# Attention's constant fills: ahead of the first scores, or beside the first head's steps

### Which function is being tuned?

```python
# cross (layer 0, first part)
Q = (layernorm(x) @ Wq.T + bq)  # heads of width 32; K, V likewise from the 2048 context tokens
scores = einsum('bhqd,bhkd->bhqk', Q, K) / sqrt(32)
attn = einsum('bhqk,bhkd->bhqd', softmax(scores), V)
x = x + attn @ Wo.T + bo
# self (layer 0, second part), beside a mixture of 8 experts
attn = softmax(einsum('bqhd,bkhd->bhqk', q, k) / sqrt(hd))
x = x + einsum('bhqk,bkhd->bqhd', attn, v) + moe_out
# layer 1: 5 sampled keys per query and head (gathered rows), then a sparse expert network
```

### Which lines change?

Before, VectorE filled all four rows of ones and both `oT` tiles ahead of the first maxima. After, the row of the first head is filled when the first head's maxima are done; the rows of the next three heads and the two tiles are filled in the first four steps of head 0, each ahead of that step's maxima. TensorE waits for a head's row at that head's first step, and ScalarE for the two tiles where it first copies into one. The four pieces of `then.prepare` move from head 0 to head 1.

```diff
             def step(j, u, s, left):          # TensorE
                 n = j * HU + u
                 if s == 0:
+                    pe.wait_ge(preset, u + 1)
                     for i in range(2):
                         pe.wait_ge(a_free[i], n * (NA + 1) + (NA + 1))
...
-            pe.wait_ge(preset, HU + 2)
             for a in range(NA + 1):
                 unit(0, 0, a)
...
             def copy_out(j, u):               # ScalarE
                 i = u % 2
                 act.wait_ge(o_full[i], j * 2 + (u // 2 + 1))
+                act.wait_ge(preset, HU + 2)
...
-            act.wait_ge(preset, HU + 2)
             max_row(0, 0)
...
             def step(j, u, s, left):          # VectorE
                 row = s < NK and (1, NA) in units[s]
                 mine = sums.get((j * HU + u, s), ()) if sums else ()
-                if then and j * HU + u == 0 and s < 4:
+                if isinstance(j, int) and j * HU + u == 0 and s < 4:
+                    if s < HU - 1:
+                        ones(s + 1)
+                    else:
+                        for i in range(2):
+                            dve.memset(oT[i][:, :], 0.0).then_inc(preset, 1)
+                if then and j * HU + u == 1 and s < 4:
                     then.prepare(dve, s)
...
-            for u in range(HU):
+            def ones(u):
                 dve.memset(kst[u][96:97, :].bitcast(F32), 1.0).then_inc(preset, 1)
+
             for i in range(2):
                 dve.sem_inc(o_free[i], 1)
-                dve.memset(oT[i][:, :], 0.0).then_inc(preset, 1)
             for a in range(NA + 1):
                 unit(0, 0, a)
+            ones(0)
             for a in range(EARLY):
                 unit(0, 1, a)
```

### What does the profiler show before the change?

The page is one execution under the profiler, slowest core; times in us unless marked ns, Lnnn a source line. Parts: engine busy times, 40 slices in busy tenths (PEclk is TensorE's granted clock), DMA queues, the critical chain, the costliest instruction groups (busy, mean ns, idle before and its releaser), DMA issues. The chain is left out here.

```text
span 3995.1 us, 39407 instructions
## 1 busy us (share of the span) xinstructions
PE 3472.3 (87%) x13568; PEld 1853.4 (46%) x13568; DVE 2311.7 (58%) x3962; ACT 1343.9 (34%) x1694; POOL 1376.1 (34%) x1381
## 2 busy tenths in 40 slices
PE   8999699999899899959999988998949736796976
PEld 6777433333478633333333337784323213343444
DVE  4442465666453365557888847666857844654542
ACT  2111055555420055513555553102515403241332
POOL 1111000000000000016566660775434777777740
PEclk9999799999999999978999998998979968898987
DMA  6554512221241221134344424425325345222210
GB/s 198 156 160 126 114 32 48 48 43 22 84 148 42 67 86 47 28 84 99 85 100 93 86 53 169 139 85 150 93 68 133 101 114 127 75 56 81 53 49 14
DMA packets 337823, 355.08 MB, mean 89 GB/s; under 512 B 207904, under 2 KB 215008, under 8 KB 337264
## 3 DMA queue, kind: packets, MB, share of 16 engines
q1 hardware_dynamic: 269232, 210.17, 20.0%
q0 software_dynamic: 55168, 136.70, 12.6%
q10 hardware_dynamic: 13248, 5.95, 0.6%
HBM read 255.91 MB, written 96.76 MB: 88 GB/s over the span
## 5 line engine op out<-in xcount | busy, mean ns | idle before, releaser
L518 POOL DMA_INDIRECT smp_rows<-table,smp_idx x1280 | 1295.2, 1012 | 1136.6 <-issue 446.2
L1189 DVE TENSOR_REDUCE cross_mx<-cross_ps_a 128x1 f32<-128x512 f32 x1024 | 659.6, 686 | 293.0 <-PE cross_ps_a L1080 284.1
L1159 ACT ACTIVATE cross_p<-cross_ps_b 128x1024 f32<-128x1024 f32 x512 | 524.3, 1024 | 500.6 <-PE cross_ps_b L1104 497.5
L1090 PE MATMUL cross_ps_o<-cross_p,cross_v 128*33 128x512 f32 x2048 | 540.7, 606 | 0.3
L1080 PE MATMUL cross_ps_a<-cross_kst,cross_qst 96*128 96x512 f32 x1024 | 366.2, 435 | 63.7 <-DVE cross_oT L1244 51.5
L1104 PE MATMUL cross_ps_b<-cross_qst,cross_kst 97*128 97x512 f32 x1024 | 372.8, 445 | 4.8 <-PE cross_ps_o L1090 4.8
L1104 PEld LDWEIGHTS cross_ps_b<-cross_qst,cross_kst 97*128 97x128 f32 x1024 | 155.4, 189 | 386.7 <-issue 384.4
L743 POOL IOTA self_pos_i<- 128x640 int32 x1 | 1.6, 1621 | 943.6 <-POOLq L86 943.6
L1080 PEld LDWEIGHTS cross_ps_a<-cross_kst,cross_qst 96*128 96x128 f32 x1024 | 201.5, 197 | 183.8 <-DVE cross_mx L1189 87.2
L1189 DVE TENSOR_REDUCE self_mx<-self_ps_a 128x1 f32<-128x512 f32 x256 | 164.9, 686 | 105.5 <-PE self_ps_a L1080 103.5
L1159 ACT ACTIVATE self_p<-self_ps_b 128x1024 f32<-128x1024 f32 x128 | 131.1, 1024 | 115.0 <-PE self_ps_b L1104 113.4
(11 more groups left out here) (465 smaller groups left out, 5665.7 us busy)
## 6 DMA issues: line engine op xcount, KB each, us to landing
smp_rows<-table,smp_idx POOLq DMA_INDIRECT x1280
table<-proj_kv POOLq DMA_DIRECT2D x32, 512.0 KB, 8.8
cross_kst<-k_hi SPq DMA_DIRECT2D x64, 256.0 KB, 4.9
moe_raw<-in_L_ffn_W_experts SPq DMA_DIRECT2D x16, 1024.0 KB, 5.7
v<-proj_vo POOLq DMA_DIRECT2D x8, 1056.0 KB, 5.8
cross_v<-v SPq DMA_DIRECT2D x32, 264.0 KB, 6.5
proj_x<-in_ctxT SPq DMA_DIRECT2D x8, 1024.0 KB
k_hi<-proj_kh POOLq DMA_DIRECT2D x8, 1024.0 KB, 4.8
```

What stands on the lines that cost most here:

```text
L518: pool.indirect_dma_start(self.rows[u][:, s, :], None, table, bass.IndirectOffsetOnAxis(self.idx[u][:, s:s + 1], 0)).then_inc(self.gathere ...
L1090: mm = pe.matmul(ps_o[u % 2][64 * i:64 * i + V1, :], v[u][:, s if KT == 1 else 2 * s + i, :], p[s % PR][:, i * HALF:(i + 1) * HALF], start ...
L1159: act.activation(p[s % PR][:, :], ps_b[s % 2][:, :], ACT.Exp, scale=SCALE).then_inc(exp_done[s % 2], 1)
L1189: dve.tensor_reduce(mx[:, a, i:i + 1], ps_a[i][:, :], X, ALU.max).then_inc(a_free[i], 1)
```

### How fast was the old version?

| | us | share of the span |
|---|---|---|
| median of the runs | 3990.76 | |
| the profiled execution | 3996.88 | |
| its span | 3995.1 | |
| TensorE busy | 3472.3 | 87% |
| VectorE busy | 2311.7 | 58% |
| ScalarE busy | 1343.9 | 34% |
| GpSimd busy | 1376.1 | 34% |

### Faster or slower?

About level: a run takes 0.47% more time than it did.

The kernel with the change took 4009.67 us (median of 10 runs, 4000.07 to 4016.19) against 3990.51 us for the kernel before (10 runs, 3987.0 to 3997.51). The ratio is 1.0047, with a 95% interval of 1.0038 to 1.0057: slower by 19 us, where 3985 to 3995 us was forecast. The profiled execution took 4009.07 us, with a span of 4006.9 us.

What follows compares the result with a forecast made beforehand. The prediction took TensorE to bound head 0's steps. Its terms, -3.4 - 0.3 + 4.2 + 1.0 - 2.5, summed to -1.0 us, 0.03% of the time: no change, 3990 us expected, between 3985 and 3995.

Steps and rivals of the forecast that it cites:

- The start: Heads of the attention stages: first product released earlier, by the load; 1.7 us won in each cross stage, 0.3 in the last.
- The fills in head 0: Head 0's first four steps, cross stages: moved fills make TensorE's scores wait for a free bank; 2.1 us lost in each.
- The first self stage: First self stage: fills of 0.91 us each and the preparation moved to head 1 cost about 1 us together.
- The preparation: Last two stages: moved one head later, it finds the mask there; about 1 us won in one, 1.5 in the other.
- The way to the other side: Each stage: fill delays passed on at every step, preparation meeting sampling pieces; 2.5 us more each, 4002 us; slower at 0.04.

### Why was the prediction wrong?

The forecast was no change, 3990 us (3985 to 3995); measured were 4009.67 us, 19 us slower. The main cause is that the change puts VectorE's work, the constant fills and the preparation, into steps in which TensorE waits for VectorE's maxima; behind such waits TensorE also ran at 1.2 GHz for longer. Two experiments show where the loss comes from. With the six fills in head 0's steps, and the preparation left there as before, the kernel took 4001.77 us (ratio 1.0026); with the same early starts but the fills done by GpSimd, it took 3987.02 us (ratio 0.9987). The fills' place on VectorE is there 0.39%, about 16 us (9 to 22 by the two intervals). And with the preparation of one stage alone, the first half of batch 1's self attention, left in head 0, the changed kernel took 4000.1 us (ratio 1.0017 against 1.0047), about 12 us less. The two figures don't add up to 19 us and needn't: in the first, fills and preparation share their steps, and in the change they don't. With the fills moved in the cross stages alone the kernel took 3991.93 us (ratio 1.0007, not clear of zero), so most of the loss lies in the self stages.

- *The start: 3.7 us won in all.* Right in kind. From the first load to the first product, the cross stages went from 9.8 to 7.3 us and from 9.8 to 9.0, and the load released the product. That is 3.3 us there, as the sum of 3.4 had it, but not 1.7 in each: the product came 5.1 us after the third transfer of keys was issued in the one and 6.8 in the other, where 5.9 had been taken for both. The agreement of the sums is luck. The three self stages changed by -0.6, +0.1 and +0.7 us, where -0.3 was forecast for the last.

- *The fills in head 0: 2.1 us lost in each cross stage.* Right in mechanism, too small by about a third in one and more than a half in the other: head 0 lost 4.7 and 3.0 us with the change, and 3.7 and 3.0 in another kernel with the same fills there. Two sizes were missing. Each fill costs VectorE 2.24 us in these steps, 1.76 and 0.48 idle ahead of it, so that at full clock a step with one takes 3.12 us in place of 2.10. And TensorE, made to wait at 1.2 GHz, rose to 2.4 GHz later: in the first cross stage's head 0 it waited 1.2 us longer, the mean granted clock was 0.76 in place of 0.84, and 3.5 of the 4.7 us lost were busy time. With the second cross stage's fills moved into later steps, at 2.4 GHz, each still cost 1.0 us. The Trainium skill ("TensorE: Matmul & The Clock Gate", Part 1: The HAM clock gate) says that a hardware monitor sets TensorE's rate by how busy the array has been recently; the later rise behind the wait here, 0.76 in place of 0.84, agrees with that.

- *The first self stage: about 1 us lost.* Too small by half: it lost 1.9 us, 0.6 in head 0 and 1.2 in head 1, to which the preparation moved. With the preparation moved alone it lost 1.3.

- *The preparation: about 2.5 us won in the two halves of batch 1.* This step failed. The prediction saw that the mask's transfer would no longer be awaited. That held: with the preparation moved alone, head 0 of the first half took 8.4 us in place of 10.3. But the sum has nothing for the fills in head 0 of the halves, and with the change that head took 10.1 us, so they took 1.7 us back. And it took the preparation itself, in head 1, to be nearly free in its slots. In the first half it was not: the sum over the mask, 2.29 us, and a piece of VectorE's work for the next layer's sampling, 0.81 us, stood between a head's maxima, TensorE waited 2.2 us there and 1.3 at the row of maxima ahead, and then fell from 2.4 to 1.2 GHz for 10.2 us. That stage's first four heads took 57.3 us in place of 50.3, 7.0 lost where 1 to 1.5 were to be won; with its preparation left in head 0, 52.9 us. With the preparation moved alone the same two waits came with no fall of the clock, and that stage took 52.9 us and the kernel 3992.95 us (ratio 1.0010). That the moved fills bring the fall isn't shown: in the second half it was the kernel with the preparation alone whose clock fell behind its waits (mean grant 0.87), and the change's stayed up (1.00).

- *The way to the other side.* The prediction named slower by 2.5 us in each stage, 4002 us, through fills passed on from step to step and a preparation that meets the sampling pieces, and gave slower 0.04. Both came, and with the clock they reached 4009.67 us. The error was to count each delay once, as idle time of VectorE that was or wasn't there, and not what TensorE's clock does behind it.

What stays open: the two profiled executions, of the kernel before and of the changed one, differ by 11.8 us in span and not by the 19 us of the medians (the one before was 6 us above its median). In this pair the first heads of the five attention stages are 18.7 us longer, the earlier starts of the cross stages give back 3.3, and the rest of the program 3.6. How often the clock falls in the first half in other executions wasn't seen, and the 12 us that its preparation costs by the ratios are more than the 4.4 us of the trace.

### What carries over to other kernels?

Work that is taken off the head of a stage isn't gone: before it is moved between steps, compare it, with the idle time ahead of each instruction, with the slack of the engine in that step, and where the steps have none, give it to an engine that has nothing to do there. A wait put on TensorE is to be costed twice, as the wait and as the clock behind it, most of all in the steps in which the clock has not yet risen. And an instruction may cost its engine more than the length of its row: where several of a kind follow one another, take the distance between their starts.

### What did the runs show of the hardware?

- The products of TensorE took longer in all, not only later: 3491.9 us of busy time in place of 3472.3 for the same 13568 products. The longer time at 1.2 GHz (mean grant 0.919 after 0.921) explains at most some 12 of the 19.6 us.
- The same two waits, 1.3 and 2.2 us, were followed by 1.2 GHz in one execution (granted clock 0.78 over the head) and by 2.4 GHz in another (1.00); two of 0.7 and 1.5 us by a mean grant of 1.00, 0.87 and 0.76 in three kernels. The waits alone don't settle it.
- VectorE stood idle for 0.48 us ahead of each fill of one row of 2048 elements among the maxima, and 0.27 us ahead of those of 1024; what it waits for the profile doesn't show ("issue"). Where the fills followed one another, before the change, they started 2.14 us apart (rows of 1.76 us) and 1.07 us (rows of 0.91 us).
- GpSimd filled the four rows of 2048 in 7.03 us and the two tiles in 0.99, much like VectorE (1.76 us for a row, 1.02 for the two tiles).
